# Two-layer cross attention with experts: first norm by pairs, one-column products on VectorE, xn added at the mean, ones early, another order of steps

## The edit

- x is normalised in the first layer for one pair at a time (stats, norm, xnT and qk per pair) and not for both at once.
- The products with one column (xn times qb_weight, for the scores' constant) leave TensorE: a row qb_row is made in a new step fuse:3, and VectorE multiplies it with xn and sums (step qb).
- In the second attention xn is added in the instruction that scales the mean (avg); the turned sum is then copied by ScalarE, where VectorE added xnT.
- The matrix of ones is set first, and 12 filler products of it stand ahead of everything on TensorE; the fillers have counts of their own: 12, 2, 2 and 3 at the start, and 2, 3 and 4 later (warm:3,2, warm:6,3, warm:4,4).
- STEPS has another order throughout. The order of the DMA queue stays. New kinds of step (flip, flipd) are defined but not used.

```diff
-WARM = 3
...
 STEPS = """
-    warm:4 stats:0 fuse:0 warm:2 xnT:0 exp:0,0,0 warm:3 norm:0 qk kc max:0,0,1 score:0,0,1 score:0,0,0 score:0,0,2 qs
-    fuse:1 max:0,0,0 max:0,0,2 exp:0,0,1 top:0,0 exp:0,0,2 max:0,1,0 score:0,1,0 exp:0,1,0 max:0,1,1 score:0,1,1
-    score:0,1,2 max:0,1,2 turn:0,0,0 top:0,1 s2 vc turnd:0,0,2 s2exp s2mix turn:0,0,1 exp:0,1,1 turn:0,1,0 avg:0,0
-    exp:0,1,2 sum:0,0,0 rows sum:0,0,1 sum:0,0,2 p2 turnd:0,1,2 on:0,0 turn:0,1,1 s2c gate:0 c2s:0 sum:0,1,0 mix:0
-    sum:0,1,1 sum:0,1,2 stats:1,0 avg:0,1 on:0,1 xnT:1,0 norm:1,0 gate:1 c2s:1 mix:1 fuse:2 tile:0,9,0 tile:0,1,0
-    stats:1,1 tile:0,0,0 tile:0,5,0 hu:0,9,0 xnT:1,1 norm:1,1 tile:0,8,0 hu:0,1,0 hu:0,5,0 hu:0,0,0 lg:0 tile:0,6
-    hu:0,8,0 softmax:0 rank:0 tile:0,3 gates:0 tile:0,0,1 hu:0,6 tile:0,4 tile:0,2 tile:0,1,1 hu:0,3 hu:0,0,1 tile:0,7
-    hu:0,2 hu:0,1,1 gt:0 hu:0,4 hu:0,7 inner:0,1,0 innerd:0,4 innerd:0,2,0 innerd:0,5,0 innerd:0,3 innerd:0,0
-    inner:0,6 innerd:0,1,1 penalty down:0,4 innerd:0,7 down:0,8,0 down:0,9,0 down:0,1,0 down:0,3 down:0,5,0 down:0,6
-    down:0,2,0 inner:0,2,1 down:0,0 tile:0,5,1 down:0,7,0 y:0,0 tile:0,8,1 any hu:0,5,1 yT:0,0 stats:2,0 down:0,7,1
-    down:0,1,1 hu:0,8,1 down:0,2,1 innerd:0,5,1 norm:2,0 hu:0,9,1 tile:0,9,1 down:0,5,1 xnT:2,0 anyrow down:0,8,1
-    y:0,1 down:0,9,1 qw:0 yT:0,1 score:1,0,0 stats:2,1 max:1,0,0 norm:2,1 max:1,0,2 max:1,0,1 score:1,0,2 score:1,0,1
...
+    stats:0,1 stats:0,0 warm:0,12 fuse:0 norm:0,0 xnT:0,0 warm:1,2 xnT:0,1 warm:2,2 norm:0,1 fuse:3 warm:5,3 qk:0
+    fuse:1 qb score:0,0,1 kc max:0,0,1 max:0,0,2 max:0,0,0 top:0,0 score:0,0,0 score:0,0,2 qk:1 qs exp:0,0,2 vc
+    exp:0,0,0 s2 score:0,1,1 score:0,1,0 max:0,1,1 exp:0,0,1 max:0,1,2 max:0,1,0 s2exp score:0,1,2 turn:0,0,0 fuse:2
+    turn:0,0,1 top:0,1 exp:0,1,2 s2mix turnd:0,0,2 sum:0,0,0 sum:0,0,1 exp:0,1,0 turnd:0,1,2 avg:0,0 p2 turn:0,1,0
+    sum:0,0,2 exp:0,1,1 s2c on:0,0 turn:0,1,1 gate:0 c2s:0 mix:0 sum:0,1,0 rows sum:0,1,1 sum:0,1,2 stats:1,0 warm:3,2
+    avg:0,1 on:0,1 xnT:1,0 gate:1 norm:1,0 c2s:1 warm:6,3 tile:0,0,0 tile:0,1,0 xnT:1,1 mix:1 stats:1,1 norm:1,1
+    tile:0,8,0 hu:0,1,0 hu:0,0,0 lg:0 hu:0,8,0 softmax:0 tile:0,9,1 rank:0 hu:0,9,1 tile:0,3 tile:0,6 gates:0
+    tile:0,5,0 tile:0,4 hu:0,5,0 tile:0,2 hu:0,6 hu:0,3 tile:0,7 tile:0,5,1 hu:0,4 hu:0,2 hu:0,7 gt:0 hu:0,5,1
+    tile:0,0,1 hu:0,0,1 innerd:0,4 inner:0,6 innerd:0,7 innerd:0,5,0 tile:0,9,0 innerd:0,3 innerd:0,2,0 inner:0,1,0
+    hu:0,9,0 down:0,4 innerd:0,0 down:0,6 down:0,7,0 down:0,8,0 down:0,3 tile:0,1,1 down:0,0 down:0,5,0 y:0,0
+    down:0,1,0 inner:0,2,1 down:0,9,0 down:0,2,0 tile:0,8,1 any hu:0,1,1 yT:0,0 stats:2,0 down:0,9,1 down:0,7,1
+    innerd:0,5,1 hu:0,8,1 down:0,2,1 norm:2,0 innerd:0,1,1 warm:4,4 down:0,5,1 anyrow y:0,1 down:0,8,1 xnT:2,0
+    down:0,1,1 qw:0 penalty yT:0,1 stats:2,1 max:1,0,1 score:1,0,1 norm:2,1 max:1,0,0 score:1,0,0 score:1,0,2 xnT:2,1
...
         least_lead = W["least_lead"].rearrange("p (e j) -> p e j", e=E)
-        fused = sb("fused", [128, D + 3])
-        A0, qk_bias, qb_bias, qb_weight = (fused[:, a:b] for a, b in [(0, D), (D, D + 1), (D + 1, D + 2), (D + 2, D + 3)])
+        fused = sb("fused", [128, 2 * D + 2])
+        A0, qk_bias, qb_row, qb_bias = (fused[:, a:b] for a, b in [(0, D), (D, D + 1), (D + 1, 2 * D + 1),
+                                                                  (2 * D + 1, 2 * D + 2)])
         up = [sb("up0", [128, 2, L0_TILES * 128]), sb("up1", [128, 2, L1_ROWS])]
...
+        qb_terms = sb("qb_terms", [128, PAIRS, D])
...
@@ -423,7 +434,7 @@
 
         @block.gpsimd
         def _(pool):
-            for tile, value in [(minus_half[:, :], -0.5), (ones[:, :], 1.0), (masked[:, :], MASKED),
+            for tile, value in [(ones[:, :], 1.0), (minus_half[:, :], -0.5), (masked[:, :], MASKED),
                                 (zeros[:, :], 0.0), (p2[:, :, :], 0.0), (gates3[:, :, :], 0.0)]:
                 pool.memset(tile, value).then_inc(zeroed, 1)
             pool.memset(yT[:, :], 0.0).then_inc(zeroed, 1)
...
+            pool.wait_ge(zeroed, 2)
...
@@ -533,30 +545,33 @@
                 if last:
                     mm.then_inc(y_done[b], 1)
 
-            def keep_warm(name):
-
-                pe.wait_ge(zeroed, 2)
+            def keep_warm(name, count):
+
+                pe.wait_ge(zeroed, 1)
                 await_ring(pe, name)
-                for k in range(WARM):
+                for k in range(count):
                     mm = pe.matmul(ring(name)[:, 0:128], ones[:, :], ones[:, :], start=True, stop=True)
-                    if k >= WARM - 2:
-
-                        mm.then_inc([ring_filled, emptied(name)][k - (WARM - 2)], 1)
+                    if k >= count - 2:
+
+                        mm.then_inc([ring_filled, emptied(name)][k - (count - 2)], 1)
 
             for kind, *at in SCHEDULE:
                 name = fill_of(kind, *at)
                 if kind == "warm":
-                    keep_warm(name)
+                    keep_warm(name, at[1])
                 elif kind == "fuse":
 
                     await_ring(pe, name)
                     if at == [0]:
                         pe.wait_ge(first_in, 16)
 
+                        mm = products_of(name, [(0, D, W["Wqc"], W["Wks"]), (D, 1, W["Wks"], W["bq_c"])])
+                    elif at == [3]:
+
+                        pe.wait_ge(first_in, 16)
                         pe.wait_ge(bqk_done, 1)
-                        pe.wait_ge(zeroed, 2)
-                        mm = products_of(name, [(0, D, W["Wqc"], W["Wks"]), (D, 1, W["Wks"], W["bq_c"]),
-                                                (D + 1, 1, ones[:, :], bqk[:, :]), (D + 2, 1, W["Wqc"], W["bk_s"])])
+                        pe.wait_ge(zeroed, 1)
+                        mm = products_of(name, [(0, D, W["bk_s"].to_broadcast([128, 128]), W["Wqc"]), (D, 1, ones[:, :], bqk[:, :])])
                     elif at == [1]:
 
                         pe.wait_ge(second_in, 16)
@@ -583,17 +598,17 @@
                     pe.wait_ge(xn_done, due("norm", *at))
                     transposes(name, [xn[:, s, :] for s in pairs_in(span(*at[1:]))])
                 elif kind == "kc":
-                    await_ring(pe, name, copied=["xnT0"])
+                    await_ring(pe, name, copied=["xnT0,0", "xnT0,1"])
                     pe.wait_ge(second_in, 16)
                     products_of(name, [(0, GT, W["WkcT"], xnT[:, :])]).then_inc(ring_filled, 1)
                 elif kind == "qk":
 
-                    await_ring(pe, name, copied=["xnT0", "fuse0"])
-                    products_of(name, [(0, GT, A0, xnT[:, :])] + [
-                        (GT + s, 1, xnT[:, columns(span(s))], qb_weight) for s in range(PAIRS)]).then_inc(ring_filled, 1)
+                    s, = at
+                    await_ring(pe, name, copied=[f"xnT0,{s}", "fuse0"])
+                    products_of(name, [(0, PAIR, A0, xnT[:, columns(span(s))])]).then_inc(ring_filled, 1)
                 elif kind == "vc":
 
-                    await_ring(pe, name, copied=["xnT0", "fuse1"])
+                    await_ring(pe, name, copied=["xnT0,0", "xnT0,1", "fuse1"])
                     products_of(name, [(s * 2 * D, 2 * D, xnT[:, columns(span(s))], WvcT_VG) for s in range(PAIRS)]
                                 ).then_inc(ring_filled, 1)
                 elif kind == "s2":
...
@@ -687,7 +708,7 @@
             for kind, *at in SCHEDULE:
                 name = fill_of(kind, *at)
                 if kind == "fuse":
-                    copy(name, [fused[:, :], products, A1][at[0]])
+                    copy(name, [fused[:, 0:D + 1], products, A1, fused[:, D + 1:2 * D + 2]][at[0]])
                 elif kind == "qs":
                     act.wait_ge(ring_filled, filled(name))
                     act.activation(qsT[:, :, :].rearrange("p k t -> p (k t)"), ring(name)[:, 0:2 * GT],
...
                     layer, s, c = at
                     copy(name, pT[:, s, 4 * c:4 * c + 4, :].rearrange("p j t -> p (j t)"))
-                elif kind == "on" and at[0] == 0:
+                elif kind == "on":
                     copy(name, onT[:, columns(span(at[1]))])
                 elif kind == "gate":
 
@@ -798,10 +823,19 @@
                                                 ALU.subtract, ALU.mult)
                     ins.then_inc(xn_done, 1)
                 elif kind == "qk":
+                    s, = at
                     wait_filled(name)
-                    dve.tensor_scalar(minus_qb[:, :], ring(name)[:, GT:GT + PAIRS], qb_bias, -SCALE, ALU.add, ALU.mult)
-                    dve.tensor_scalar(qk[:, :], ring(name)[:, 0:GT], qk_bias, SCALE, ALU.add, ALU.mult
+                    await_copy(dve, "fuse0")
+                    dve.tensor_scalar(qk[:, columns(span(s))], ring(name)[:, 0:PAIR], qk_bias, SCALE, ALU.add, ALU.mult
                                       ).then_inc(emptied(name), 1)
+                elif kind == "qb":
+                    await_copy(dve, "fuse3")
```

(89 more changed lines are left out.)

## The computation

```python
# x: 32 x 56 x 128, ctx: 32 x 1500 x 128; each core has 4 samples of x and ctx
# L0 cross attention on xn = layernorm(x), softmax over 1500 context rows:
#   scores  = (xn Wqc' + bq_c)(ctx Wks' + bk_s)' / sqrt(128);  char2sub = softmax(scores) (ctx Wvs' + bv_s)
#   scores2 = (ctx Wqs' + bq_s)(xn Wkc' + bk_c)' / sqrt(128);  sub2char = interp(softmax(scores2) (xn Wvc' + bv_c), 56)
#   gate    = sigmoid(concat(char2sub, sub2char) Wg' + bg)
#   return gate * char2sub + (1 - gate) * sub2char
# L1 attention: q = layernorm(x) wi, k = v = ctx wi, masked scores: return q + softmax(scores) v
x = x + _L0_xattn_ref(_layernorm(x), ctx_1024, ...)
x = x + _L0_ffn_ref(_layernorm(x), ...)      # 8 experts of 128, top 2, and 2 shared
x = x + _L1_xattn_ref(ctx_1024, ctx_1024, _layernorm(x), L1_xattn_wi, mask)
x = x + _L1_ffn_ref(_layernorm(x), ...)      # 8 experts of 176, top 2, and a shared one of 352
```

## Baseline

| what | value |
|---|---|
| timed, two runs | 98.47 and 108.24 us (median 103.35) |
| the profiled execution | 97.81 us |
| its span, slowest core | 96.0 us (cores 94.9 to 96.0) |
| granted TensorE clock | 1.000 on seven cores, 0.997 on core 6 |
| TensorE matmul busy | 82.9 us (86%) |
| VectorE, ScalarE, GpSimd busy | 55.5, 38.5, 12.2 us |
| chain that ended last | PE 64%, DMA 17%, DVE 7% |
| transfer of the first feed-forward's weights up, 1,280 KB | 14.3 us from issue to landing |
| TensorE busy in 0 to 21, 21 to 36, 36 to 42, 42 to 56 us | 15.37, 14.47, 5.11, 12.56 us |
| TensorE busy in 56 to 60, 60 to 75, 75 to 96 us | 3.12, 14.01, 18.23 us |

### Profiler output for the unedited kernel

One profiled execution on the slowest core, in us unless ns is written; L12 is line 12 of the kernel. 1 busy time (PEld: TensorE's weight loads), 2 busy tenths in 40 slices (PEclk: granted clock), 3 DMA queues, 4 the chain that ended last, 5 costly groups with the idle time before them and its releaser, 6 DMA issues.

```text
span 96.0 us, 1866 instructions; the slowest of 8 cores (94.9 to 96.0 us)
## 1 busy us (share of the span) xinstructions
PE 82.9 (86%) x628; PEld 67.3 (70%) x628; DVE 55.5 (58%) x208; ACT 38.5 (40%) x102; POOL 12.2 (13%) x33
## 2 busy tenths in 40 slices
PE   5299699749999986996998896999979799999990
PEld 5199425109999885995897532398968699998970
DVE  0140446417987548888966586291735789768321
ACT  3211001913865044583733107867403485563310
POOL 7020000200000202000410120000020100034900
PEclk9999999999999999999999999999999999999998
DMA  1999999999999999999600000000000000000001
GB/s 33 290 189 260 288 325 324 274 321 335 323 334 308 307 283 337 323 262 239 227 3 3 7 0 0 0 0 0 10 0 0 0 0 0 7 0 0 0 0 55
DMA packets 5352, 13.60 MB, mean 142 GB/s; under 512 B 512, under 2 KB 2816, under 8 KB 5088
## 3 DMA queue, kind: packets, MB, share of 16 engines
q1 hardware_dynamic: 5056, 12.57, 43.3%
q10 hardware_dynamic: 288, 0.92, 3.5%
HBM read 13.36 MB, written 0.13 MB: 140 GB/s over the span
## 4 chain that ended last, share of the span: by engine, by line
PE 64%; DMA 17%; DVE 7%; SPq 4%; issue 3%; POOL 2%; ACT 0%; DVEq 0%; ACTq 0%
PE ps L509 17%; DMA cols<-in_ctxT 17%; PE ps L498 12%; PE ps L466 10%; PE ps L531 9%; PE ps L480 7%; PE ps L472 5%; SPq L397 3%; PE ps L660 3%; POOL rstd L442 2%; DVE xn L797 1%; DVE stats L786 1%; DVE on L898 1%; DVE x L772 1%; DVE mv L789 1%
## 5 line engine op out<-in xcount | busy, mean ns | idle before, releaser
L509 PE MATMUL ps<-xnT,up 128*128 128x112 f32 (+2 forms) x136 | 21.8, 309 | 0.2 <-DVE hu L998 0.2
L509 PEld LDWEIGHTS ps<-xnT,up 128*128 128x128 f32 (+1 forms) x136 | 20.0, 189 | 0.6 <-issue 0.4
L480 PE MATMUL ps<-cols,qk 128*64 128x500 f32 x48 | 11.3, 594 | 3.4 <-DMA cols<-in_ctxT 2.9
L531 PE MATMUL ps<-hu,down 128*128 128x112 f32 (+2 forms) x64 | 11.7, 318 | 0.4 <-DVE hu L1009 0.4
L498 PE MATMUL ps<-rows,pT 125*64 125x128 f32 (+1 forms) x192 | 11.4, 275 | 0.0
L498 PEld LDWEIGHTS ps<-rows,pT 125*64 125x64 f32 (+1 forms) x192 | 10.4, 137 | 0.6 <-issue 0.3
L998 DVE SCALAR_TENSOR_TENSOR hu<-sg,ps 128x112 f32<-128x112 f32 (+2 forms) x34 | 9.7, 314 | 1.4 <-ACT sg L736 1.0
L531 PEld LDWEIGHTS ps<-hu,down 128*128 128x128 f32 (+1 forms) x64 | 9.8, 193 | 0.9 <-DVE hu L1009 0.6
L736 ACT ACTIVATE sg<-ps 128x224 f32<-128x224 f32 (+2 forms) x24 | 7.1, 319 | 7.0 <-PE ps L509 6.4
L480 PEld LDWEIGHTS ps<-cols,qk 128*64 128x64 f32 x48 | 3.1, 136 | 9.0 <-DMA cols<-in_ctxT 5.5
L442 POOL TENSOR_TENSOR rstd<-var,minus_half 128x1 f32<-128x1 f32 (+1 forms) x7 | 4.0, 571 | 41.7 <-DVE var L791 41.7
(11 more groups left out here) (139 smaller groups left out, 107.7 us busy)
## 6 DMA issues: line engine op xcount, KB each, us to landing
rows<-in_ctx SPq DMA_DIRECT2D x12, 256.0 KB, 12.2
cols<-in_ctxT SPq DMA_DIRECT2D x6, 500.0 KB, 12.0
up<-in_up SPq DMA_DIRECT2D x1, 1760.0 KB, 22.3
up<-in_up SPq DMA_DIRECT2D x1, 1280.0 KB, 14.3
down<-in_down SPq DMA_DIRECT2D x1, 896.0 KB, 24.0
second_w<-in_second_w ACTq DMA_DIRECT2D x1, 770.0 KB, 8.6
down<-in_down SPq DMA_DIRECT2D x1, 640.0 KB, 16.3
spread<-in_spread SPq DMA_DIRECT2D x1, 336.0 KB, 22.7
```

Source lines behind the costliest of these rows:

```text
L480: mm = pe.matmul(ring(name)[HALF * half:HALF * half + HALF, 0:CHUNK], qk[:, s * PAIR + HALF * half:s * PAIR + HALF * half + HALF], cols[:, ...
L509: mm = pe.matmul(ring(name)[0:M, part * n:part * n + n], up[layer][:, part, t * 128:t * 128 + M], xs, start=True, stop=True)
L531: mm = pe.matmul(ps[:, SUM_BANKS[b], real_columns(sl)], down[layer][0:M, t, :], hu[0:M, t, real_columns(sl)], start=first, stop=last)
```

## Forecast, written ahead of the run

Bound by the context's transfer until 20.6 us, then TensorE. First attention 1.5 us earlier, less two tiles at 0.44 us each, left 0.6 to 0.9; taken as 1.0 off 98.47, giving 97.5 us, range 95.8 to 99.0.

## Measured

The edit cost 1.3% of the run time.

The changed kernel is slower: the ratio of its runs to those of the kernel before is 1.0126, 95% interval 1.0091 to 1.016, so clear of the noise and within 2%. The medians of all runs are 100.49 us after and 97.9 us before. The prediction had 97.5 us, 95.8 to 99.0.

The account below looks back on a forecast made before the run.

Parts of the forecast that it names:

- The gain of the first attention: First attention, pair 1: s2 and vc products (1.76 us) ahead of the last score chunk bring xnT about 1.5 us earlier.
- The two tiles behind the turn: Two split tiles that filled the wait before xnT of pair 1 now come behind it, costing 0.44 us each.
- the start: Kernel start: normalisation by pairs, ones early and one-column products moved end nothing, as scores already wait for data; counted zero.
- adding xn at the mean: At the mean: a 0.30 us VectorE addition on the chain becomes a 0.27 us ScalarE copy; counted as nothing.
- The rival for a slower kernel: Late fillers, 2.2 us, fall on the chain and the earlier attention is lost awaiting weights: 100.7 us; chance 0.05 (over 2% slower).

## Review

### Why the prediction was wrong

The kernel was forecast to become 1.0 us faster and became slower: the median of all runs went from 97.9 to 100.49 us. The main cause of the loss is a fall of TensorE's clock that the new order lets in. Ahead of the turn of xn of pair 1 (its transpose ahead of the first feed-forward), at 37 us, the change has two split tiles and short fillers where the kernel before had four tiles and the product of wiT. TensorE is busy for 2.06 of the 3.4 us ahead on the slowest core, and was for 2.51 us before the change. Behind that, on some cores and in some executions, the granted clock is 0.5 (1.2 GHz) for 3.4 us, and such a core is 1.6 us later: from the turn to the first gates it takes 8.95 us, and 7.35 on a core that kept 2.4 GHz. Of 192 core executions of the changed kernel, 65 have a mean clock of 0.985 or less, with a median span of 97.0 us where that mean is about 0.982 and 98.5 us below it, against 95.4 us for the rest. That count is an upper bound for the fall behind the turn, as the mean does not tell where the clock was low: in the profiled execution two of the three such cores fell there, and the third at 7.7 to 11.2 us. The metric is the slowest of eight cores, and 23 of the 24 executions have at least one core with a lowered mean.

The evidence is in four runs on one chip, where the kernel before took 97.28 us and the changed kernel itself was not timed. With six more products of ones in that wait, no core fell in 80 core executions and the kernel took 97.07 us, a ratio of 0.9989 to the kernel before. With two more tiles there, no core fell in 32, but it took 99.26 us, as a new idle time opened behind the turn. Without the late fillers 20 of 32 fell, and the time was 100.49 us. And the kernel before, with two of its four tiles moved behind the wait and nothing else, had falls on 17 of 32 and took 100.4 us instead of 97.28; 1.0 us of that is the moved tiles themselves, seen on a core that kept its clock. The same six products placed behind the wait, on another chip, helped nothing: 101.76 us, where the change alone took 99.47 and the kernel before 97.52. That comparison is weaker, as there a second lowering of the clock, to 0.81 from about 21 us on, lies over it.

Point by point:

- The forecast was about 1.0 us faster, 97.5 us in a range of 95.8 to 99.0. The step that failed is that the sum had no term for the clock. It took the moved tiles at their 0.44 us each, and saw the wait only as idle time. The missing term is 1.6 us on each core that falls, and 23 of 24 executions had at least one core with a lowered clock. The sum itself was also rounded up: its terms left 0.6 to 0.9 us (1.5 less twice 0.44 is 0.6), and nothing in it makes that 1.0. And it started from one run of 98.47 us, where the kernel before has a median of 97.9.
- The gain of the first attention was mis-sized. The prediction gave 1.5 us to moving the s2 and vc products (1.76 us) ahead of the last score chunk. Measured, the turn of xn of pair 1 comes 0.31 us earlier (median of the cores, 37.65 to 37.34 us), or 0.64 us earlier counted from the first score. The wait for the last columns did not hold them in full: from the first score to the end of the last it is 9.40 us, and was 8.88 before, as TensorE goes almost without a pause through that stretch. From the last score to the turn it is 15.39 us after 16.48, a gain of 1.09 where 1.76 less 0.2 was counted; where the other 0.5 us went was not looked into.
- The two tiles behind the turn were counted at 0.88 us. Moved alone in the kernel before they cost 1.0 us at full clock, so the price was about right; but in the changed kernel, with other steps of that stretch moved too, the way from the turn to the first gates went only from 7.11 to 7.35 us, so 0.24 us. So, apart from the clock, the order is a tie: cores that kept it have a median span of 94.9 us in both kernels on one chip; on the other it is 94.6 us with the wait filled and 94.8 for the kernel before.
- That the start is worth nothing was right. The first score is at 12.24 us before and 12.37 after (medians), when the first columns have landed.
- That adding xn at the mean is worth nothing was right within what is seen: from the first score of the second attention to the last turn of xn it is 20.05 us before and 19.93 after.
- The rival for a slower kernel was the late fillers on the chain, at 2.2 us, for 100.7 us. The kernel got slower, but not by that way: taking them out gave more falls, and the time was 100.49 us; cores that kept their clock had a median of 94.5 us without them. That 100.7 lies close to the measured time is luck.

In the Trainium skill, "TensorE: Matmul & The Clock Gate", Part 1: The HAM clock gate, the clock is said to be set by how busy the array has been, with a monitor that runs on its own and does not start with the kernel. The trace fits both: in the kernels with more work in the wait no core fell, and two cores of one execution did the same 2.06 us of work in the same stretch, and one was granted 0.53 behind it while the other kept 1.00.

What stays open: that two more real tiles in the wait cost 1.49 us of idle time later is put down to held PSUM banks, which is read from the timeline and not isolated; and what part of the loss on the chip where a clock of 0.81 showed as well is that and not the fall to 0.5. In the one profiled execution of the changed kernel there, the 0.81 cost 2.0 and 2.1 us up to the turn on two cores, and the fall 1.5 us more on one of them. Why cores with the same work fell or did not fall is not shown either.

### What to carry to other kernels

When work is moved out of a wait, look at how busy TensorE is left in and around that wait, and then at the granted clock behind it on every core and in stretches of a few us, as a mean clock of 0.982 hid where it was low; a fall of 3.4 us to half speed cost 1.6 us, as much as nearly four split tiles of 0.44 us. Here filling the wait was worth more than the work moved out of it: six unread products took away the falls, where the same six behind the wait only added their own 1.4 us. What fills the wait must hold nothing that is needed soon: two real tiles in the same place kept the clock too, and lost 1.49 us behind it. With eight cores and the slowest as the metric, something that hits a third of the core executions showed in 23 of 24 executions.

### What the runs showed of the hardware that was not expected

The clock fell while TensorE still worked: it had been busy for 2.06 of 3.4 us, and its longest pause was 1.33 us. With the late fillers left out, the lower level held for 6.8 us and not for 3.4 on three of eight cores, on one of them after 1.23 of 3.2 us busy. Not every fall showed a cost: the core that fell at 7.7 to 11.2 us began its first score at 12.84 us, and two cores that did not fall began at 12.88 and 12.93.

On one of the chips a granted clock of 0.81 showed, from about 21 us on, in the changed kernel and in the one with six more products of ones behind the wait. In the profiled execution with those products, cores 2 and 3 had it until 36 us and cores 4 to 7 for 4 to 5 us, while cores 0 and 1 kept 1.00; in that of the changed kernel it was cores 0 and 1 for 15 us, and cores 2 and 3 kept 1.00. The 15 us at 0.81 cost such a core 1.9 to 2.1 us. The Trainium skill, "TensorE: Matmul & The Clock Gate", Part 1: The HAM clock gate, tells of a peak-current limiter that takes a whole die to 13/16 (0.8125) once three of its cores run dense matmuls. The level agrees with 0.81; that it takes the whole die does not, as two cores of the die were at 1.00 in that time, and here the measurement decides. The cause of this lowering was not tried.
